# Query taps from the fourth half unit on computed by POOL, and router logits with the padded weights stationary in four output partition groups

## The chip, the cores and the metric

One core of a Trainium2 chip runs the whole kernel. The metric is the device time of one execution in microseconds (us), smaller is better. The number given for a kernel is the median of its runs. A profile is one further execution, with a time of its own.

## The reference

A transformer layer: a cross-attention on x (2 batches, 1024 tokens, 256 features) and a sparse mixture of experts.

```python
q, k, v = heads(x @ Wq), heads(x @ Wk), heads(x @ Wv)     # 16 heads of 16
attn = where(mask, 0, q @ k.T * scale)                     # causal mask
attn = conv3x3(attn, kernels)                              # one 3x3 kernel per batch and head
p = softmax(where(mask, -inf, attn))
x = x + (p @ v) @ proj_W + proj_b

for _ in range(2):                                         # LOOPS, on a layer norm of x
    zn = rmsnorm(z) * norm_w
    macro = softmax(zn @ w_macro.T)                        # 4 groups, the best 2 are kept
    micro = softmax(zn @ w_micro)                          # 2 experts per group, the best 1
    z = z + sum(combine[e] * (silu(zn @ w1[e].T) @ w2[e].T))   # 8 experts, 512 hidden
```

The 3x3 kernels come from a small network on the context.

## The kernel before

The kernel has three blocks. block1 makes q, k, v and the 3x3 kernels. block2 is the attention. block3 is the projection and the experts.

**block2.** The convolution over query and key positions is folded into the operands. Along queries it is three taps: for each of the three key shifts j, a filtered query qf[j] = sum over i of kernel[i, j] * q shifted by i - 1. Filtered queries against three shifted key rows then give convolved scores as one product of 48 rows. Each operand is split into a high part (rounded, fp32r) and its remainder (low part), for precision. All that is done per *half unit* n = 0 to 7. A unit u = n // 2 is 8 heads of one batch (128 partitions), a half is 512 query columns. For a half unit:

- `taps(n, steps)` on VectorE (DVE): nine steps. Three TENSOR_SCALAR (line 1133) and six SCALAR_TENSOR_TENSOR (line 1139) of 128x512, which multiply by a per-partition factor and add. They write qf and the partial sums q1a, q2a, q2b.
- `round_q(n)` on ScalarE (ACT, line 953): qhi = rounded qf, one cast of 128x1536.
- `low_parts(n)` on VectorE (line 1149): qlo = qf - qhi.
- `write_high(n)` and `write_low(n)` on the queue of SyncE (SP): qhi and qlo go to a scratch in DRAM; for an even n >= 2 write_low also writes the unit's khi and klo, which `round_keys(u)` on GpSimd (POOL, lines 896 and 898) has made.
- `prepare(n)` on POOL (lines 912 to 916): ten products and sums of 128x512, the terms `dprod` for the entries next to the diagonal, which the "diag" items sum on TensorE (PE).

The heads are worked on in groups of four, g = 0 to 7, one *stage* each. A stage has 12 slots (ITEMS): four with the first 512 queries (key tiles 0 to 3), eight with the second (key tiles 4 to 7, then 0 to 3). In each slot PE makes four heads' scores in two pairs (lines 1065, 1066, 1070), ScalarE takes the exponentials of a pair (line 962), and PE multiplies them with v one slot later (`weigh`, line 1085; four heads in four groups of 32 output partitions). Between the scores PE takes *ring items* (`ring_take`), which VectorE drains in the same order (`ring_give`), from three PSUM banks: the raw scores of the **next** group, of which VectorE takes the maximum ("max", lines 1032 and 1169, 1173), "diag" (line 1022; in odd stages, slots 3 and 9, 16 matmuls each), "turn" (line 1037, the maxima turned into a row, which then goes into the operand Q1 by a DMA of ScalarE's queue) and "out" (line 1042). The maxima of the next group start in slot 2.

Engines work through their own lists in order; a wait holds back all that is behind it. halves_of(g) = g + 2 says which half unit is made in stage g: VectorE does the nine steps between its ring items, in slots 0 to 2 (3 to 5 in stage 0), ScalarE rounds in slot 3 (6), VectorE does low_parts in slot 5 (8). So half units 2 to 7 are made in stages 0 to 5; 0 and 1 ahead of stage 0. SP's list of stage g: load_kq1(g+1), which waits for the end of stage g-1, and brings the keys K and the queries' first half Q1 of the next group (16 DMAs), load_q1_high(g+1), with write_high(n) ahead of it or behind it, write_ao(g-1, 1), load_q2(g+1, 0), load_vprev(g+1), write_low(n), write_ao(g, 0), and at the end load_q2(g+1, 1), which waits for the last scores of stage g. POOL's list: round_keys for even n, own_terms(g) (lines 926 to 933), prepare(n).

**block3.** 23 tiles of 128 sorted tokens per phase, four phases (2 loops, 2 batches), after a phase -1 that makes the projection and the first router. In a tile PE does hidden (line 1800), turn_x, turn_h, then the side items of the *next* phase's router, then outward of the tile two before (line 1822). The side items in a router: "x" (eight transposes each, tiles 10 and 11), "logits" (tile 12, lines 1756 to 1760), "counts", "slots". VectorE takes the logits out of PSUM in less_maximum (line 2043), ScalarE exponentiates them in the next tile's step, and VectorE ranks, counts and sorts. Logits before: for each of 8 token tiles and 2 chunks of features, the tile of xnT is loaded as the weights (128x128 f32) and 12 columns of the router `wr` are streamed, so 16 loads and 16 matmuls. Side items take the two PSUM banks misc[0] and misc[1] in turn.

Of the kernel before, what the change touches and what calls it, by code (L numbers as in the profile page):

```python
# [101 lines left out]
TAP_AT = 3  # L102


def halves_of(g):
    return g + 2 if g + 2 < 2 * NU else None
# [558 lines left out]
def block2(nc, sem, ident, qT, kT, vaug, vaug_t, kerP, consts, khi, klo, K, qs_d, ks_d, vrow_d, ao_d):  # L665
# [3 lines left out]
    with ExitStack() as ctx:  # L669
# [107 lines left out]
        def _(sp):  # L777
# [86 lines left out]
            for g in range(NG):  # L864
                n = halves_of(g)
                if 1 <= g < NG - 1:
                    load_kq1(g + 1)
                    if g % 2 and n is not None:
                        write_high(n)
                    load_q1_high(g + 1)  # L870
                    if g % 2 == 0 and n is not None:
                        write_high(n)
# [5 lines left out]
                if g == 0:  # L878
                    write_high(n)
                if n is not None:  # L880
                    write_low(n)
                write_ao(g, 0)
                if g + 1 < NG:
                    load_q2(g + 1, 1)
# [5 lines left out]
        def _(pool):  # L890
# [27 lines left out]

            def own_terms(g):
# [17 lines left out]
            for g in range(NG):  # L937
                n = halves_of(g)
                if n is not None and n % 2 == 0:
                    round_keys(n // 2)  # L940
                own_terms(g)
                if n is not None:
                    prepare(n)

        @block.scalar
        def _(act):
# [41 lines left out]
            for g in range(NG):  # L988
                for i in range(NI):
# [11 lines left out]
                    if i == TAP_AT * (1 + later(g)) and halves_of(g) is not None:  # L1001
                        round_q(halves_of(g))
# [112 lines left out]
        def _(dve):  # L1115
# [121 lines left out]
            for g in range(NG):  # L1237
                n, at = halves_of(g), TAP_AT * later(g)
                for i in range(NI):
# [6 lines left out]
                    steps = range(3 * (i - at), 3 * (i - at) + 3) if n is not None and 0 <= i - at < 3 else ()  # L1246
                    for m in range(max(len(items), len(steps))):
                        for it in items[m:m + 1]:
                            ring_give(it)
                        for step in steps[m:m + 1]:  # L1250
                            taps(n, [step])
                    if n is not None and i == at + 5:
                        low_parts(n)
# [185 lines left out]
def block3(nc, sem, ident, vkeep, x, ao_d, x1_d, xs_d, ys_d, proj_W, wrT, w1T, w2T, out):  # L1439
# [19 lines left out]
    with ExitStack() as ctx:  # L1459
# [5 lines left out]
        wr = sb("wr", [P, DC, NE12])  # L1465
# [63 lines left out]
        first_rows = sem("first_rows")  # L1529
# [15 lines left out]
        def items_at(ph, i):  # L1545
# [5 lines left out]
            if n < PH:  # L1551
                return {X_AT: [("x", n, 0, q) for q in range(2)], X_AT + 1: [("x", n, 1, q) for q in range(2)],
                        X_AT + 2: [("logits", n)], X_AT + 6: [("counts", n)], SLOTS_AT: [("slots", n)]}.get(i, [])
# [39 lines left out]
        def _(sp):  # L1593
# [3 lines left out]
            sp.dma_start(wr[:], wrT.rearrange("(c p) n -> p c n", p=P)).then_inc(small_in, 16)  # L1597
# [57 lines left out]
        def _(pool):  # L1655
            s = Steps(pool, pool_steps)
            for t, v in ((tri, 0.0), (onesb, 1.0)):
# [66 lines left out]
        def _(pe):  # L1724
            def take(it):
# [28 lines left out]
                elif kind == "logits":  # L1754
                    for q in range(2):
                        wait_drained(pe, ("x", n, 1, q))
                    for t in range(HT):
                        for c in range(DC):
# [583 lines left out]
```

## Time and profile before

| | us |
|---|---|
| median of 3 runs | 1102.61 |
| lowest, highest | 1100.21, 1104.45 |
| the profiled execution | 1096.23 |
| its span | 1094.5 |

| engine | busy us | share of the span |
|---|---|---|
| PE (matmul) | 923.3 | 84% |
| PEld (weight load) | 675.2 | 62% |
| DVE (VectorE) | 643.6 | 59% |
| ACT (ScalarE) | 420.6 | 38% |
| POOL (GpSimd) | 380.9 | 35% |

The attention lies at 161 to 620 us of the span, block3 behind it. A busy share is an average over stages with different limits, so the tables by stage and the engines' timelines say more. The profile also gives the clock that was granted to PE, as a share of 2.4 GHz: it has two levels, 1.0 and 0.5. A busy time of PE at the lower level is work that takes twice as long. Times of an instruction overlap those of its neighbours somewhat where an engine is pipelined. "[1.11 <-DVE mx L1169]" behind a line is the idle time ahead of it and what ended it.

### The profile page before, as it was taken

The numbers are of one execution on the slowest core, as the hardware profiler recorded it, in microseconds if no ns is written. First come the engines' busy times: TensorE is split into PE (matmuls) and PEld (weight loads), VectorE is DVE, ScalarE is ACT, GpSimd is POOL, SyncE is SP. The second block draws the span as 40 slices with busy tenths as digits, with TensorE's granted clock in tenths as the row PEclk, the third lists the DMA queues.
The fourth block names the chain that finished last, engine by engine and source line by source line (L and its number), as shares of the span: only waits on it lengthen the run. The fifth ranks groups of instructions, "written<-read, shape, count | busy, mean of one in ns | idle before, by whom it ended". The sixth has DMA issues, their size and how long they took to land. (4 is left out here: it accounts for less than half of the span.)

```text
span 1094.5 us, 17369 instructions
## 1 busy us (share of the span) xinstructions
PE 923.3 (84%) x5328; PEld 675.2 (62%) x5328; DVE 643.6 (59%) x1752; ACT 420.6 (38%) x739; POOL 380.9 (35%) x411
## 2 busy tenths in 40 slices
PE   4768449899999999999999643699999999999992
PEld 2456236455656565656565333588888888888892
DVE  6851555676668677766482068653646466465434
ACT  0423201233343334343445343255446446544441
POOL 6111290416041522323001100335465454647541
PEclk8777655587888879796999865699999999999997
DMA  7051242125162535444331293122134124414524
GB/s 269 28 164 39 78 153 70 59 103 174 57 204 86 150 102 145 145 117 136 99 96 35 81 341 135 34 88 97 55 121 140 59 68 141 141 54 142 173 68 135
DMA packets 89024, 125.39 MB, mean 115 GB/s; under 512 B 27619, under 2 KB 58086, under 8 KB 88806
## 3 DMA queue, kind: packets, MB, share of 16 engines
q1 hardware_dynamic: 79590, 99.97, 28.7%
q0 software_dynamic: 8832, 24.13, 6.4%
q8 instruction: 52, 0.85, 0.3%
q14 instruction: 38, 0.31, 0.1%
q10 hardware_dynamic: 512, 0.13, 0.1%
HBM read 82.62 MB, written 41.44 MB: 113 GB/s over the span
## 5 line engine op out<-in xcount | busy, mean ns | idle before, releaser
L962 ACT ACTIVATE Pt<-spair 128x1024 f32<-128x1024 f32 (+1 forms) x192 | 154.5, 811 | 283.6 <-PE spair L1070 213.8
L1032 PE MATMUL ring<-K,Q 96*128 96x256 f32 (+3 forms) x377 | 173.9, 487 | 26.0 <-DMA Q<-q_parts_scratch 18.1
L1169 DVE CUSTOM_DVE_ANT_0 ring<-ring,max_mask 128x512 f32<-128x512 f32 (+3 forms) x281 | 141.4, 527 | 57.3 <-PE ring L1032 55.3
L1065 PE MATMUL spair<-Q,K 97*128 97x512 f32 (+3 forms) x384 | 161.9, 422 | 5.8 <-issue 4.1
L1066 PE MATMUL spair<-Q,K 96*128 96x512 f32 (+3 forms) x384 | 150.2, 391 | 0.0
L1696 POOL DMA_INDIRECT y_tokens<-yo,y_row x92 | 97.4, 1059 | 119.5 <-ACT yo L1896 110.7
L1688 POOL DMA_INDIRECT xd<-x_tokens,x_row x92 | 100.8, 1096 | 108.3 <-DVE x_row L2163 81.4
L1032 PEld LDWEIGHTS ring<-K,Q 96*128 96x128 f32 x377 | 89.1, 245 | 73.5 <-DVE mx L1169 34.1
L2283 DVE TENSOR_TENSOR xTlo<-xb,xThi 128x256 fp32r<-128x256 f32 x92 | 39.0, 424 | 151.3 <-ACT xThi L1927 150.9
L926 POOL TENSOR_TENSOR esum<-e 128x32 f32<-128x32 f32 x8 | 2.0, 252 | 304.3 <-ACT e L975 187.4
L1065 PEld LDWEIGHTS spair<-Q,K 97*128 97x128 f32 x384 | 85.5, 223 | 36.1 <-issue 23.5
L1915 ACT ACTIVATE h<-hb 128x512 f32<-128x512 f32 x92 | 55.0, 598 | 106.1 <-PE hb L1800 106.1
L1085 PE MATMUL pv<-Pt,vaug 128*32 128x512 f32 (+3 forms) x768 | 94.2, 574 | 0.1
L1066 PEld LDWEIGHTS spair<-Q,K 96*128 96x128 f32 x384 | 85.5, 223 | 7.5
L1173 DVE TENSOR_REDUCE mx<-ring 128x1 f32<-128x512 f32 x96 | 66.1, 689 | 32.9 <-PE ring L1032 32.5
L1800 PE MATMUL hb<-w1hi,xThi 128*128 x184 | 61.6, 416 | 18.9 <-DVE xTlo L2283 15.9
L1070 PE MATMUL spair<-mask_k,identb 128*128 128x130 bf16 (+2 forms) x288 | 72.5, 252 | 0.0
L1822 PE MATMUL yb<-w2hi,hThi 128*128 x368 | 67.6, 306 | 1.6 <-ACT yo L1896 0.9
L2278 DVE TENSOR_TENSOR hTlo<-tb,hThi 128x512 fp32r<-128x512 f32 x92 | 63.6, 691 | 8.4 <-ACT hThi L1921 3.8
L1896 ACT COPY yo<-yb 128x256 f32<-128x256 f32 x92 | 34.4, 374 | 80.7 <-PE yb L1822 80.7
L1070 PEld LDWEIGHTS spair<-mask_k,identb 128*128 128x128 bf16 x288 | 31.7, 110 | 50.7 <-issue 47.5
L1800 PE MATMUL hb<-w1lo,xThi 128*128 x184 | 59.4, 405 | 0.0
(333 smaller groups left out, 1701.4 us busy)
## 6 DMA issues: line engine op xcount, KB each, us to landing
Q<-q_parts_scratch SPq DMA_DIRECT2D x256, 96.0 KB, 2.2
K<-k_parts_scratch SPq DMA_DIRECT2D x64, 192.0 KB, 3.5
yg<-y_tokens SPq DMA_DIRECT2D x32, 256.0 KB
q_parts_scratch<-qhi SPq DMA_DIRECT2D x8, 768.0 KB, 3.7
q_parts_scratch<-qlo SPq DMA_DIRECT2D x8, 768.0 KB, 3.7
w1lo<-in_w1T SPq DMA_DIRECT2D x8, 512.0 KB, 10.1
w2lo<-in_w2T SPq DMA_DIRECT2D x8, 512.0 KB, 9.7
x_tokens<-xn SPq DMA_DIRECT2D x4, 1024.0 KB, 4.4
```

The costliest lines, as they stand in the source:

```text
L962: nc.scalar.activation(Pt[:, n % 2, 2 * pair:2 * pair + 2, off:QB], spair[pair][:, :, off:QB], ACT.Exp).then_inc(p_ready, 1)
L1032: last = nc.tensor.matmul(bank[:, 0:hi - lo], Q1[0:MROW, slot, qt * P:(qt + 1) * P], K[0:MROW, slot, lo:hi], start=True, stop=True)
L1065: nc.tensor.matmul(bank[:, o:QB], K[:, slot, keys], Q1[:, slot, q0:q1], start=True, stop=False)
L1066: last = nc.tensor.matmul(bank[:, o:QB], K[0:MROW, slot, keys], Q2[:, qb, h, o:QB], start=False, stop=not masked)
L1070: last = nc.tensor.matmul(bank[:, a:b_], identb[:], mask_k[:, ma - kt * P:mb - kt * P], start=False, stop=True)
L1085: last = nc.tensor.matmul(pv[32 * h:32 * h + 32, off:QB], vaug[:, c0:c0 + 32], Pt[:, n % 2, h, off:QB], start=(kt == FIRST_KT[qb]), stop=( ...
L1169: nc.vector.tensor_tensor_reduce(bank[:, 0:width], bank[:, 0:width], max_mask[:, QB - diag:QB - diag + width], 1.0, -BIG, ALU.add, ALU.max ...
L1173: nc.vector.tensor_reduce(mx[:, h, col:col + 1], bank[:, 0:width], X, ALU.max).then_inc(ring_free, 1)
L1688: pool.indirect_dma_start(xd[:, n % XB, :], None, xs_d[ph % B], at, bounds_check=T - 1).then_inc(xd_in[n % XB], 16)
L1696: pool.indirect_dma_start(ys_d[ph % B], at, yo[:, n % SL, :], None, bounds_check=2 * T + NTILE * P - 1).then_inc(y_out[n % SL], 16)
L1800: last = nc.tensor.matmul(hb[n % 2][:], xT[a][:, n % 2, c * P:(c + 1) * P], w1[b_][:, c, bass.ds(at, F)], start=(m == 0), stop=(m == 3 * D ...
L1822: last = nc.tensor.matmul(yb[:], hT[a][:, n % 2, f * P:(f + 1) * P], w2[b_][:, f, bass.ds(at, D)], start=(m == 0), stop=(m == 3 * FC - 1))
```

## The change

In the attention, half unit 2 stays with VectorE in stage 0. Half unit 3 is made by POOL at the end of stage 0's list (after round_keys(1), now behind own_terms(0), and prepare(2)), rounded by ScalarE in slot 0 of stage 1, with low_parts in slot 1. Half units 4 to 7 are made by POOL in stages 1 to 4 (half_of(g) = g + 3), between own_terms (and round_keys) and prepare. ScalarE rounds them in slot 9, VectorE does low_parts in slot 11. [...] In SP's list write_high and write_low of half units 4 to 7 stand behind write_ao(g, 0) and ahead of load_q2(g+1, 1).

In block3 `wr` is padded with zeros to 32 columns (a memset on POOL, for which SP's load of it waits) and is the stationary operand: 8 matmuls of 256 token columns each into four groups of 32 output partitions. ScalarE copies the result (128x256) to `lgT`, and a second side item "logits_t", behind the outward of the same tile, transposes it in two pieces into PSUM; less_maximum reads it there.

```diff
@@ -100,10 +100,11 @@
-def halves_of(g):
-    return g + 2 if g + 2 < 2 * NU else None
+ROUND_AT = 9
+
+
+def half_of(g):
+    return g + 3 if 1 <= g and g + 3 < 2 * NU else None
@@ -862,24 +863,25 @@
             for g in range(NG):
-                n = halves_of(g)
                 if 1 <= g < NG - 1:
                     load_kq1(g + 1)
-                    if g % 2 and n is not None:
-                        write_high(n)
+                    if g == 1:
+                        write_high(3)
                     load_q1_high(g + 1)
-                    if g % 2 == 0 and n is not None:
-                        write_high(n)
+                if g == 1:
+                    write_low(3)
                 if g >= 1:
                     write_ao(g - 1, 1)
                 if g + 1 < NG:
                     load_q2(g + 1, 0)
                     load_vprev(g + 1)
                 if g == 0:
-                    write_high(n)
-                if n is not None:
-                    write_low(n)
+                    write_high(2)
+                    write_low(2)
                 write_ao(g, 0)
+                if half_of(g) is not None:
+                    write_high(half_of(g))
+                    write_low(half_of(g))
                 if g + 1 < NG:
                     load_q2(g + 1, 1)
             write_ao(NG - 1, 1)
@@ -916,6 +918,25 @@
                     nc.gpsimd.tensor_tensor(dp, dp, pa[:], ALU.add).then_inc(dprod_ready, 1)
                     pool.wait_ge(dprod_ready, 2 * n + kind + 1)
 
+            def taps(n):
+
+                u, half = divmod(n, 2)
+                t0 = half * QB
+                pool.wait_ge(qhi_ready, n)
+                pool.wait_ge(qlo_ready, n)
+                q = [ucol(qT, u, t0, i - 1) for i in range(3)]
+                k = [[kerP[:, u, 3 * i + j:3 * i + j + 1] for j in range(3)] for i in range(3)]
+                q_, a1, a2, b2 = tap_buffers(n)
+                mid = {0: (q_[:, 0, :], q_[:, 0, :]), 1: (a1, a1), 2: (a2, b2)}
+                for j in range(3):
+                    s.mark(nc.gpsimd.tensor_scalar(mid[j][0], q[2], k[2][j], None, ALU.mult))
+                for i, j in ((i, j) for i in (1, 0) for j in range(3)):
+                    src, dst = (mid[j][0], mid[j][1]) if i == 1 else (mid[j][1], q_[:, j, :])
+                    s.link(nc.gpsimd.tensor_scalar(pa[:], q[i], k[i][j], None, ALU.mult))
+                    s.link(nc.gpsimd.tensor_tensor(dst, src, pa[:], ALU.add))
+                pool.wait_ge(pool_steps, s.n)
+                pool.sem_inc(taps_done, 1)
+
             def own_terms(g):
 
                 b, h0, w = g // 4, GH * (g % 4), g % 2
@@ -935,11 +956,17 @@
             prepare(0)
             prepare(1)
             for g in range(NG):
-                n = halves_of(g)
-                if n is not None and n % 2 == 0:
-                    round_keys(n // 2)
                 own_terms(g)
+                if g == 0:
+                    round_keys(1)
+                    prepare(2)
+                    taps(3)
+                    prepare(3)
+                n = half_of(g)
                 if n is not None:
+                    if n % 2 == 0:
+                        round_keys(n // 2)
+                    taps(n)
                     prepare(n)
@@ -998,8 +1025,12 @@
                         own_exps(g)
                     if i == low_at(g) + 4 and g + 1 < NG:
                         place_max(g + 1, 0)
-                    if i == TAP_AT * (1 + later(g)) and halves_of(g) is not None:
-                        round_q(halves_of(g))
+                    if g == 0 and i == 2 * TAP_AT:
+                        round_q(2)
+                    if g == 1 and i == 0:
+                        round_q(3)
+                    if i == ROUND_AT and half_of(g) is not None:
+                        round_q(half_of(g))
@@ -1243,14 +1273,18 @@
                         own_scores(g)
                     if i == low_at(g) + 3 and g + 1 < NG:
                         finish_max(g + 1, 0)
-                    steps = range(3 * (i - at), 3 * (i - at) + 3) if n is not None and 0 <= i - at < 3 else ()
+                    steps = range(3 * (i - TAP_AT), 3 * (i - TAP_AT) + 3) if g == 0 and 0 <= i - TAP_AT < 3 else ()
                     for m in range(max(len(items), len(steps))):
                         for it in items[m:m + 1]:
                             ring_give(it)
                         for step in steps[m:m + 1]:
-                            taps(n, [step])
-                    if n is not None and i == at + 5:
-                        low_parts(n)
+                            taps(2, [step])
+                    if g == 0 and i == TAP_AT + 5:
+                        low_parts(2)
+                    if g == 1 and i == 1:
+                        low_parts(3)
+                    if i == NI - 1 and half_of(g) is not None:
+                        low_parts(half_of(g))
...
-        wr = sb("wr", [P, DC, NE12])
+        wr = sb("wr", [P, DC, 32])
+        lgT = sb("lgT", [P, T // 4])
...
@@ -1594,7 +1629,8 @@
             sp.dma_start(xn[:, 0:HT // 2, :], half_rows(ao_d, 0)[:, 0:HT // 2, :]).then_inc(first_rows, 16)
             sp.dma_start(xn[:, HT // 2:HT, :], half_rows(ao_d, 0)[:, HT // 2:HT, :]).then_inc(rows_in, 16)
             sp.dma_start(proj_w[:], proj_W.rearrange("(c p) n -> p c n", p=P)).then_inc(small_in, 16)
-            sp.dma_start(wr[:], wrT.rearrange("(c p) n -> p c n", p=P)).then_inc(small_in, 16)
+            sp.wait_ge(wr_cleared, 1)
+            sp.dma_start(wr[:, :, 0:NE12], wrT.rearrange("(c p) n -> p c n", p=P)).then_inc(small_in, 16)
...
+            nc.gpsimd.memset(wr[:], 0.0).then_inc(wr_cleared, 1)
@@ -1754,10 +1791,15 @@
                 elif kind == "logits":
                     for q in range(2):
                         wait_drained(pe, ("x", n, 1, q))
-                    for t in range(HT):
-                        for c in range(DC):
-                            last = nc.tensor.matmul(bank[:, t * NE12:(t + 1) * NE12], xnT[:, c, t * P:(t + 1) * P],
-                                                    wr[:, c, :], start=(c == 0), stop=(c == DC - 1))
+                    for c in range(DC):
+                        for j in range(4):
+                            last = nc.tensor.matmul(bank[32 * j:32 * j + 32, 0:T // 4], wr[:, c, :],
+                                                    xnT[:, c, j * T // 4:(j + 1) * T // 4], start=(c == 0),
+                                                    stop=(c == DC - 1))
+                elif kind == "logits_t":
+                    wait_drained(pe, ("logits", n))
+                    for f in range(2):
+                        last = nc.tensor.transpose(bank[:, f * P:(f + 1) * P], lgT[:, f * P:(f + 1) * P], ident[:])
@@ -1846,10 +1888,13 @@
                 if 1 <= n <= ALL:
                     turn_h(n - 1)
                 if n < ALL:
-                    for it in items_at(*divmod(n, NTILE)):
+                    items = items_at(*divmod(n, NTILE))
+                    for it in items[0:1] if ("logits_t", n // NTILE + 1) in items else items:
                         take(it)
                 if n >= 2:
                     outward(n - 2, expert_of(n - 2))
+                if n < ALL and ("logits_t", n // NTILE + 1) in items:
+                    take(items[1])
@@ -1879,6 +1924,12 @@
                         if first_use and n >= B:
                             act.wait_ge(squared, 3 * HT // 4 * (n - B + 1))
                         drained(nc.scalar.copy(xnT[:, c, q * 512:(q + 1) * 512], misc[k % 2][:]), it)
+                    if it[0] == "logits":
+                        k = index[it]
+                        act.wait_ge(misc_full, k + 1)
+                        if n:
+                            act.wait_ge(misc_full, index[("logits_t", n - 1)] + 1)
+                        drained(nc.scalar.copy(lgT[:], misc[k % 2][:, 0:T // 4]), it)
@@ -2037,10 +2088,11 @@
 
             def less_maximum(n):
 
-                it = ("logits", n)
+                it = ("logits_t", n)
                 i = index[it]
                 dve.wait_ge(misc_full, i + 1)
-                ins = eng.tensor_copy(lg[:], misc[i % 2][:, 0:HT * NE12].rearrange("p (t n) -> p t n", t=HT))
+                by_tile = misc[i % 2][:, 0:2 * P].rearrange("p (f j e) -> p f j e", f=2, j=4)[:, :, :, 0:NE12]
+                ins = eng.tensor_copy(lg[:].rearrange("p (j f) n -> p f j n", f=2), by_tile)
```

## Rows read from the trace of the kernel before

**Rows 1.** Busy time by stage (us, busy and count per engine, PEclk, DMA share, GB/s): stages 1, 2, 4, 6.

```profile
246.80:307.70 60.90, 58.78 (x319) 36.38 (x319) 42.12 (x123) 21.76 (x29) 20.26 (x16) 0.80 0.37 110
307.70:360.90 53.20, 51.05 (x287) 30.62 (x287) 39.21 (x116) 21.66 (x29) 16.86 (x14) 0.87 0.48 150
...
421.80:476.50 54.70, 52.17 (x287) 31.24 (x287) 39.98 (x116) 21.65 (x29) 16.63 (x14) 0.84 0.47 146
...
537.30:582.40 45.10, 44.65 (x288) 27.22 (x287) 30.89 (x105) 20.38 (x28) 3.71 (x4) 1.00 0.42 118
```

**Rows 2.** Busy time by stretch: stage 4's start and low part, and three short ones.

```profile
421.80:434.40 12.60, 10.07 (x69) 6.30 (x68) 8.04 (x21) 5.63 (x9) 4.76 (x5) 0.99 0.76 215
434.40:451.30 16.90, 16.90 (x66) 9.46 (x65) 11.96 (x34) 5.92 (x7) 11.87 (x10) 0.50 0.53 161
...
407.00:411.00 4.00, 4.00 (x15) 1.75 (x14) 1.81 (x5) 1.93 (x2) 0.00 (x0) 0.58 0.00 0
832.00:838.00 6.00, 4.65 (x29) 4.18 (x30) 5.23 (x16) 4.24 (x9) 2.85 (x3) 1.00 0.00 0
...
854.00:858.00 4.00, 4.00 (x18) 3.31 (x17) 0.31 (x2) 0.66 (x2) 1.33 (x2) 0.57 0.03 11
```

**Rows 3.** Timeline (start, us, what, idle before) of PE in stage 4, of VectorE in stage 6.

```profile
431.96 0.66 PE L1042 MATMUL ring<-ident,oT 128*128 128x128 f32 x4 [1.11 <-DVE mx L1169]
...
542.00 0.28 DVE L1178 COPY mrow<-ring 16x128 f32<-16x128 f32 x1 [5.73 <-PE ring L1037]
```

**Rows 4.** The chain that ended last (start us, us, what), at the first and the second router.

```profile
662.58 6.64 PE misc L1759 x32
...
754.11 3.48 PE misc L1759 x32
757.58 1.88 PE yb L1822 x12
```

**Rows 5.** Groups by line and form on POOL (count, busy us, mean ns, idle before).

```profile
L1709 POOL TENSOR_SCALAR xn<-z,sd 128x256 f32<-128x256 f32 x3 | 3.7, 1221 | 19.9 <-DVE sd L1980 19.9
...
L1711 POOL TENSOR_TENSOR xn<-xn,vkeep 128x256 f32<-128x256 f32 x3 | 2.2, 740 | 0.2
```

**Rows 6.** Timeline of POOL in stage 1: own_terms starts, two of prepare, round_keys.

```profile
254.71 0.25 POOL L926 TENSOR_TENSOR esum<-e 128x32 f32<-128x32 f32 x1 [32.40 <-ACT e L975]
...
261.92 1.27 POOL L914 TENSOR_TENSOR dprod<-dprod,pa 128x512 f32<-128x512 f32 x1
263.27 1.27 POOL L915 TENSOR_TENSOR pa<-q2a,kT 128x512 f32<-128x512 f32 x1
...
272.22 1.04 POOL L896 CAST khi<-kT 128x1028 fp32r<-128x1028 f32 x1
273.34 2.40 POOL L898 TENSOR_TENSOR klo<-kT,khi 128x1028 fp32r<-128x1028 f32 x1
```

**Rows 7.** Timeline of VectorE in stage 0, of ScalarE in stages 1 and 6.

```profile
231.11 1.75 DVE L1149 TENSOR_TENSOR qlo<-qf,qhi 128x1536 fp32r<-128x1536 f32 x1
...
248.94 0.58 ACT L971 COPY oT<-pv 128x512 f32<-128x512 f32 x1
...
293.79 1.02 ACT L962 ACTIVATE Pt<-spair 128x1024 f32<-128x1024 f32 x1 [1.32 <-PE spair L1066]
...
573.34 1.02 ACT L962 ACTIVATE Pt<-spair 128x1024 f32<-128x1024 f32 x1 [1.81 <-PE spair L1066]
```

**Rows 8.** Timeline of SP's queue at the end of stage 5, of PE in stage 6.

```profile
533.80 3.58 SPq L831 DMA_DIRECT2D Q<-q_parts_scratch  x8
...
542.50 0.30 PE L1032 MATMUL ring<-K,Q 96*128 96x128 f32 x1 [0.23 <-DMA Q<-q_parts_scratch]
```

**Rows 9.** Timeline of PE in stage 2 and in block3, of VectorE at the first router.

```profile
320.01 0.64 PE L1085 MATMUL pv<-Pt,vaug 128*32 128x256 f32 x8
...
749.61 1.04 PE L1742 MATMUL misc<-ident,xn 128*128 128x128 f32 x8
...
669.25 0.26 DVE L2043 COPY lg<-misc 128x96 f32<-128x96 f32 x1 [2.03 <-PE misc L1759]
```

More of the change, by code:

```diff
@@ L1237, in _ @@
             for g in range(NG):
-                n, at = halves_of(g), TAP_AT * later(g)
                 for i in range(NI):
@@ L1528, in block3 @@
         ln_var, ln_std, rms_var, rms_std = (sem(n) for n in ("ln_var", "ln_std", "rms_var", "rms_std"))
-        first_rows = sem("first_rows")
+        first_rows, wr_cleared = sem("first_rows"), sem("wr_cleared")
         root_ready, pool_scaled = sem("root_ready"), sem("pool_scaled")
@@ L1552, in items_at @@
                 return {X_AT: [("x", n, 0, q) for q in range(2)], X_AT + 1: [("x", n, 1, q) for q in range(2)],
-                        X_AT + 2: [("logits", n)], X_AT + 6: [("counts", n)], SLOTS_AT: [("slots", n)]}.get(i, [])
+                        X_AT + 2: [("logits", n), ("logits_t", n)], X_AT + 6: [("counts", n)], SLOTS_AT: [("slots", n)]}.get(i, [])
             return []
```

## The prediction

> **What bounds the kernel now.** I read the page's clock row first, then the busy table cut at the attention stages, then the engines' timelines. The attention runs eight stages of twelve slots (161 to 620 us). PE is busy nearly throughout, so its time is its work over its clock. Stages 1 to 5 take 53.2 to 60.9 us at a mean clock of 0.80 to 0.87 (1, 3 and 5 are alike); stage 6, the one with the same score and maximum work but no taps, takes 45.1 us at 1.00 [rows 1]. In stage 4 PE is busy 10.07 of its first 12.6 us, and then 16.9 us run at 0.50, the lower level (1.2 of 2.4 GHz) [rows 2]. The missing time is PE waiting for a ring bank while VectorE does taps: a tap sits between two maxima, and PE waits 1.11 us for the maximum behind it [rows 3]. So stage 4 against stage 6 is 9.6 us, of it 2.5 us idle (12.60 - 10.07) and 7.1 us from the clock. Odd stages also carry two diag items of 16 matmuls of 8 columns. In the FFN PE is the chain again; each router after the first puts 3.48 us of logits on it [rows 4].
>
> **The change: taps removed from VectorE.** Stages 1 to 5 lose nine tap steps each. low_parts (1.75 us) moves to the end of slot 11, for stages 1 to 4; behind it VectorE idles 5.73 us before the turn of stage 6 [rows 3], so it costs nothing by itself. Without that cover it would delay the maxima by its 1.75 us. Worth: stages 2 and 4 go from 53.2 and 54.7 toward 45.1, if the clock stays high. Odd stages lose the bubbles (2 us of the 2.5) but keep the diags. I expect their clock to fall still, because it is at 0.58 in 407 to 411, right after the second diag, where no tap is near [rows 2].
>
> **The change: taps on POOL.** Per half unit 9 multiplies and 6 adds of 512 columns, each followed by a wait for itself. An add starts every 1.35 us (263.27 after 261.92): 6 x 1.35 = 8.1 us [rows 6]. A POOL TENSOR_SCALAR with a per-partition factor is shown only at 256 columns: 1.22 us, three times [rows 5]. Bounds for 512: 1.5 us, if a column more costs what it does in the cast (1.04 us for 1028, so 1.0 ns at most) [rows 6], and 2.4 us if all of it scales. A tensor_tensor's slope, (1.27 - 0.74)/256 = 2.07 ns [rows 5, 6], gives 1.75. I take 1.6, between the two slopes that rows show, rather than a third one of twice as much. Multiplies: 9 x (1.6 + 0.08) = 15.1. Taps: **23.2 us** (22.3 to 30.4).
> By a page of the Trainium skill (GPSIMD Engine Reference, section 4.1 Engine selection) a one-input operation on GpSimd is roughly line-rate; the row at 256 columns speaks against it. An estimate by that page would be 9 x 0.7 + 8.1 = 14.4 us, and nothing would wait for POOL.
>
> Who waits. In stage 0 taps(3) begin when low_parts(2) ends, at 231.11 + 1.75 = 232.9 [rows 7], and end at 256.1. ScalarE comes to round_q(3) in slot 0 of stage 1, when turn_out ends at 249.5 [rows 7], and all exponentials are queued behind it: the next runs at 256.1 + 1.5 = 257.6, **8.2 us late**. Against it 2 us of bubbles go. Stage 1: +6. POOL then has prepare(3) and own_terms(1), 17.5 us (254.71 to 272.22), round_keys(2), 3.5 us (to 275.74) [rows 6], and taps(4): done at 256.1 + 17.5 + 3.5 + 23.2 = 300.3, where ScalarE ends slot 9 at 294.8 + 6 = 300.8 [rows 7], so no second wait. In stages 2 to 4 POOL starts 7.9 us in (254.71 - 246.8), has own_terms (17.5 less ten products of 1.3: 4.5 us) and ends the taps 35.6 us in, 39.1 with keys; slot 9 ends 34.2 us in (571.5 - 537.3) [rows 7] plus what the stage is late by: covered. round_q is as long as the 1.5 us above and fits in the 1.81 us gap ahead of slot 10 [rows 7]. Whether POOL beside them slows the maxima no row here prices; VectorE has 14 to 19 idle us in each of these stages [rows 1]: 0, at most 1 us a stage.
>
> **SP's queue.** write_low(n) now stands ahead of load_q2(g+1, 1) and so of load_kq1(g+2), and waits for low_parts. Before, the eight Q2 issues start at 533.80, the K loads follow them, and PE waits 0.23 us for their data in slot 2 of stage 6 [rows 8], so there is no slack. After: the last maximum ends some 1.1 us behind that start (at 534.9), low_parts take to 536.7, a write has one issue (0.5 us, as a Q2 load's), Q2 from 537.2: **3.4 us late**. For n = 4 and 6 the keys' two writes (1.1 us of issue) stand there too: 4.5 us. The writes are 0.77 MB, and 1.8 MB with keys; at the 0.215 MB per us of a stage's first stretch [rows 2] that would be 3.6 and 8.4 us. Issue and bytes overlap; I take 3.4 and 4.5, upper end 8. This hits stages 2 and 4 (4.5) and 3 and 5 (3.4).
>
> Sum of the attention: stage 1 +6; stage 2 45.1 + 4.5 - 53.2 = -3.6; stage 3 -2 + 3.4 = +1.4; stage 4 49.6 - 54.7 = -5.1; stage 5 +1.4. Together **0 us**. Stages 0, 6, 7 don't change; round_keys(1) moves into POOL's idle time.
>
> **Logits.** 16 weight loads and 16 matmuls of 12 columns become 8 of 256 columns, in two rounds of four output groups. The kernel has such rounds: pv, 4 x 256 columns, 0.64 us; four transposes take 1.04 us [rows 9]. Two rounds and two transposes: 1.8 us for 3.48, so -1.7 for three routers. ScalarE's copy to lgT runs under PE's outward and stands ahead of result, which waits for that outward anyway. VectorE's less_maximum comes after 1.3 + 1.88 (an outward, at most [rows 4]) + 0.5 = 3.7 us instead of 3.48, where VectorE is idle: 0. The clock falls right after a router's logits (0.57 in 854 to 858 [rows 2]: 3.4 us low, 1.7 lost): I count one such fall back. First router: 6.64 us at the low level [rows 4]; 3.4 after, but VectorE has other work until 2.03 us before the end of it [rows 9], and ScalarE now waits for PE ahead of four weight casts: -1.6. Together 5.1 + 1.7 + 1.6 = **-8 us** (-4 to -11). SP's wait for the memset of wr: 0, since POOL does it first and SP has three issues ahead; uncovered it would be a fraction of a us.
>
> **Total**: -8 to -9 us. The profiled execution was 1096.2 (span 1094.5, 1.7 around it) and gives 1087.5; the median is 1102.6, 6.4 above it, and I predict against the median: **1094 us**.
>
> **Rivals.**
> A, forecast: the K loads' late arrival idles PE but the clock stays high in stages 2 and 4. For it: in the FFN PE idles 1.35 of 6 us at a clock of 1.00 (832 to 838) [rows 2]. Against: the new idle is longer. Chance 0.35.
> B, **slower**: in slot 2 of stages 2 and 4 PE idles the 4.5 us and the clock falls as after today's 2.5 us of idle time [rows 2]. Price 7.1 each: +14 on A, 1108. It decides once that one wait is enough to bring the level down. 0.2.
> C, the clock falls less: without bubbles the first diag's fall in stages 3 and 5 shrinks, or the loads are late by less. An odd stage has a mean of 0.80 [rows 1], so 24 us of it run low, some 4 of them after the second diag. Two stages with 20 us less at half speed: -20 on A, 1074. For it: stage 6. Against: the diag itself. 0.25.
> D, **slower**: POOL's multiply scales with its columns (2.25 us or more). Taps are 29 us: stage 1 waits 6 us more, and taps(4) end at 312 where slot 9 ends at 306.6: 5.5 more; in stages 2 and 4 the taps end 41.5 us in against 38.7, so 2.8 + 1.5 each. +20 on A, 1114. It decides from about 1.9 us a multiply. 0.15.
> E, the logits bring nothing, because a stall takes their place (PE waits for lgT, or ScalarE's order costs an exp): A + 8, 1102. 0.05.
>
> **Range and chances.** B and D lie at the top, C at the bottom; 1068 to 1112 leaves out some of D and the low end of C. Faster by over 0.5% (under 1097; about what a measurement of this kernel tells from no change): most of A (0.29), C, a little else: 0.56. Within: rest of A, half of B, E: 0.21. Slower: half of B and D: 0.23.
>
> **What would show it.** POOL TENSOR_SCALAR of 128x512 near 1.6 us; ScalarE idle some 7 us ahead of the qhi cast at the start of stage 1; PE waiting 3 to 5 us for the DMA of Q in slot 2 of stages 2 to 5; no long wait of ScalarE in slot 9; stages 2 and 4 near 50 us at a clock above 0.95, 3 and 5 near 61; logits at 1.3 us on PE. Wrong if the clock stays high in the odd stages (C), falls in the even ones (B), or multiplies are over 1.9 us (D).

## The result, and the profile after

| | before | changed |
|---|---|---|
| median us | 1102.9 (20 runs) | 1114.4 (20 runs) |
| lowest, highest | 1087.8, 1125.8 | 1103.4, 1134.6 |
| profiled execution: span | 1094.5 | 1108.6 |

The changed kernel is **slower**: ratio 1.0113 [1.0075, 1.0151]. (Ratios leave out the executions that took over 1.5% longer than the fastest of their kernel, so they need not equal the ratio of two medians, and the profiles of no_taps and fourth_next_stage below are of such longer executions, so a fall of the clock in one of their stages need not be in the ratio.) In this profile the attention's stages 1 to 6 take 360.8 us, where they took 335.6: 25.2 us more. Stage 0 takes 1.5 less, and from stage 7 to the end it is 502.2 us for 512.1: 9.9 less.

The busy table of the changed kernel (us, share, instructions):

```profile
PE 909.2 (82%) x5272; PEld 661.3 (60%) x5272; DVE 620.6 (56%) x1707; ACT 422.9 (38%) x743; POOL 487.2 (44%) x487
```

VectorE lost 23 us of work and POOL took 106 more; PE's busy time fell by 14.1, and its idle time grew by twice as much (span less busy: 199.4 for 171.2). Busy time by stage, 1 to 6, as in [rows 1], and of two of the stretches at the lower level of the clock:

```profile
245.60:312.40 66.80, 60.21 (x319) 37.52 (x319) 39.09 (x110) 23.23 (x30) 63.48 (x47) 0.77 0.36 105
312.40:369.70 57.30, 47.55 (x287) 29.27 (x287) 35.70 (x111) 21.93 (x29) 38.20 (x30) 0.91 0.44 139
369.70:438.80 69.10, 63.62 (x319) 40.57 (x319) 35.24 (x110) 21.96 (x29) 40.70 (x31) 0.73 0.33 100
438.80:497.10 58.30, 49.14 (x287) 29.89 (x287) 33.88 (x107) 21.90 (x28) 37.51 (x29) 0.88 0.48 136
497.10:561.40 64.30, 59.81 (x319) 37.37 (x319) 32.77 (x112) 20.60 (x28) 3.54 (x4) 0.79 0.36 104
561.40:606.40 45.00, 44.60 (x287) 27.14 (x287) 30.87 (x105) 20.33 (x27) 3.76 (x4) 1.00 0.43 118
321.50:331.80 10.30, 6.54 (x30) 4.62 (x30) 2.59 (x10) 1.20 (x2) 10.04 (x8) 0.52 0.87 251
376.10:406.90 30.80, 27.70 (x117) 18.99 (x117) 13.26 (x48) 6.39 (x10) 28.18 (x21) 0.51 0.48 138
```

Read length less PE busy, and PE busy against that of a stage at 1.00. Stage 2 has 9.75 us idle (2.15 before) and 47.55 busy (51.05 before; 44.60 in stage 6). So the tap bubbles went and the clock loses less than before, 2.9 us for 6.4, but a new idle time of 7.6 us more than eats it. Stage 4 is alike: 9.16 idle, 4.5 lost to the clock, a part of it in a second low stretch from 468 to 471, behind a wait of 1.03 us for a maximum. Stage 3 loses on both: 5.5 idle, and 4.8 us more busy time than stage 1 had before [rows 1]. What PE waits for between stages 1 and 6 (what, total us, times, longest), and one such wait:

```profile
PE ring L1063 <- DMA Q<-q_parts_scratch: 24.7, 4, 7.9
PE spair L1096 <- ACT Pt L989: 6.9, 2, 6.6
PE ring L1063 <- DVE mx L1200: 3.0, 5, 1.0
```

```profile
325.26 0.45 PE L1063 MATMUL ring<-K,Q 96*128 96x128 f32 x1 [7.92 <-DMA Q<-q_parts_scratch]
```

The four are 7.92, 4.57, 7.8 and 4.5 us, in slot 2 of stages 2 to 5, where before it was 0.23 in the like place [rows 8]. SP's queue at the end of stage 1, and the same eight Q2 issues at the end of stage 2:

```profile
311.97 0.52 SPq L789 DMA_DIRECT2D q_parts_scratch<-qlo  x1
312.54 0.62 SPq L792 DMA_DIRECT2D k_parts_scratch<-khi  x1
313.20 1.00 SPq L793 DMA_DIRECT2D k_parts_scratch<-klo  x1
314.30 5.72 SPq L832 DMA_DIRECT2D Q<-q_parts_scratch  x8
...
369.54 4.47 SPq L832 DMA_DIRECT2D Q<-q_parts_scratch  x8
```

The eight issues took 3.58 us [rows 8]; behind the writes they take 5.72 (with keys) and 4.47 (without). ScalarE at the start of stage 1, POOL's taps of half unit 3, and POOL's group of the multiply:

```profile
254.61 1.47 ACT L980 CAST qhi<-qf 128x1536 fp32r<-128x1536 f32 x1 [6.30 <-POOLq L938]
```

```profile
231.85 1.57 POOL L932 TENSOR_SCALAR qf<-qT,kerP 128x512 f32<-128x512 f32 x1 [9.29 <-DVE qlo L1180]
...
253.24 1.26 POOL L936 TENSOR_TENSOR qf<-q2b,pa 128x512 f32<-128x512 f32 x1
```

```profile
L935 POOL TENSOR_SCALAR pa<-qT,kerP 128x512 f32<-128x512 f32 x30 | 47.0, 1568 | 2.5
```

In the experts, PE at the second router, to [rows 4] (at the third router, from 869.50 on, the two take the same 1.07 and 0.38 us); and the clock of the stretch behind the second router's logits, then of that behind the third's, to [rows 2]:

```profile
777.91 1.07 PE L1796 MATMUL misc<-xnT,wr 128*32 128x256 f32 x16
...
780.45 0.38 PE L1802 MATMUL misc<-ident,lgT 128*128 128x128 f32 x2
```

```profile
778.00:782.00 4.00, 4.00 (x36) 3.12 (x37) 2.11 (x7) 1.46 (x4) 1.22 (x2) 1.00 0.20 66
...
874.00:878.00 4.00, 2.88 (x22) 2.56 (x21) 1.42 (x5) 3.95 (x7) 1.49 (x2) 1.00 0.20 66
```

The theory from these: **the writes of qhi, qlo and the keys, put ahead of load_q2 in SP's queue, delay the next stage's operands, and PE's wait for them also brings the clock down.** The rivals: POOL's load itself, beside VectorE and the DMAs, is the cause; or only ScalarE's waits for POOL are.

### The profile page after: what moved, and what is told of

The parts are those of the page before. It is cut to its first block and busy times, and to the rows that moved or that the text cites. A ratio compares the mean times of both kernels' runs of the same rounds, so it can differ in the third digit from the quotient of the medians.

```text
span 1108.6 us, 17303 instructions
## 1 busy us (share of the span) xinstructions
PE 909.2 (82%) x5272; PEld 661.3 (60%) x5272; DVE 620.6 (56%) x1707; ACT 422.9 (38%) x743; POOL 487.2 (44%) x487
## 5 line engine op out<-in xcount | busy, mean ns | idle before, releaser
L1725 POOL DMA_INDIRECT xd<-x_tokens,x_row x92 | 100.6, 1094 | 107.1 <-DVE x_row L2215 80.2
L1864 PE MATMUL yb<-w2lo,hThi 128*128 x368 | 59.0, 283 | 0.0
```

The costliest lines, as they stand in the source:

```text
L1725: pool.indirect_dma_start(xd[:, n % XB, :], None, xs_d[ph % B], at, bounds_check=T - 1).then_inc(xd_in[n % XB], 16)
L1864: last = nc.tensor.matmul(yb[:], hT[a][:, n % 2, f * P:(f + 1) * P], w2[b_][:, f, bass.ds(at, D)], start=(m == 0), stop=(m == 3 * FC - 1))
```

## The experiments

**The two halves apart.** taps_only has the changed attention with the old experts, logits_only the reverse.

> The change's attention with the logits of before. My theory: the attention alone makes the changed kernel slower. Its six stages 1 to 6 took 360.8 us in the changed kernel against 335.6 before, so this one should be some 22 to 25 us slower than before (ratio about 1.021). Rival: the loss is in both parts or comes from their meeting, then the ratio is under 1.015.

> The logits of the change with the attention of before. My theory: 8 to 11 us faster than before (ratio about 0.991), from some 1.7 us less per later router, the clock's fall behind the logits gone in two of them, and 1.6 us at the first. Rival: what the first part lost hid the second, and the logits give under 4 us.

| | median us (runs) | ratio | stages 1 to 5, us |
|---|---|---|---|
| taps_only | 1136.2 (5) | 1.0387 [1.0350, 1.0424] | 69.7, 63.4, 65.5, 63.4, 67.2 |
| logits_only | 1088.9 (10) | 0.9903 [0.9848, 0.9958] | 62.4, 53.2, 60.9, 54.7, 61.0 |

The attention loses and the logits gain, so both signs hold, but not the sizes: 1.0387 x 0.9903 is 1.029, and both together measured 1.011. (The two were measured beside the kernel before and not beside the changed one.) taps_only's stages 2 and 4 (windows):

```profile
306.90:370.40 63.50, 55.44 (x287) 33.69 (x287) 34.76 (x107) 21.99 (x29) 37.26 (x29) 0.78 0.41 125
...
435.90:499.30 63.40, 55.74 (x287) 33.93 (x287) 34.69 (x107) 21.95 (x28) 37.25 (x29) 0.76 0.42 125
```

The attention's program is the same as in the changed kernel, and the waits are nearly too (24.2 us in 5, the longest 7.3), but PE's busy time is 55.4 and 55.7 us for 47.6 and 49.1. How long the clock stays low behind the same wait is not fixed by the wait. What sets it, no run here shows.

**The writes back behind the loads.** loads_first:

```diff
@@ SP's list, against the changed kernel
                     load_kq1(g + 1)
-                    if g == 1:
-                        write_high(3)
+                    if 1 <= g <= 5:
+                        write_high(g + 2)
                     load_q1_high(g + 1)
-                if g == 1:
-                    write_low(3)
+                if 1 <= g <= 5:
+                    write_low(g + 2)
...
                 write_ao(g, 0)
-                if half_of(g) is not None:
-                    write_high(half_of(g))
-                    write_low(half_of(g))
```

> The changed kernel with SP's writes of half units 4 to 7 moved behind the loads of the next K and Q (into the next stage, as for half unit 3); POOL, ScalarE and VectorE as changed. My theory: the late K loads are what idles PE in slot 2 of stages 2 to 5 (4.6 and 7.9 us, 24.7 in all) and what brings the clock down there. Then these waits fall under 1 us each, stages 2 and 4 take 45 to 47 us at a clock of 1.00, and the kernel is 30 to 45 us faster than the changed one (about 1070 to 1080, ratio to before 0.97 to 0.98). Rival: POOL's longer work is what slows the attention, through the port that it shares or through late results; then PE's waits move but stages 2 and 4 stay above 53 us, and the ratio stays at 1.00 or above.

Measured: 1079.8 us (4 runs), 0.9890 [0.9813, 0.9966]. Stages 1 to 5: 68.3, 46.0, 57.4, 50.8, 57.4. Its stages 2 to 5, its waits of PE, SP's queue at the end of stage 1, ScalarE's wait for POOL, and in stage 5 the first diag and the stretch behind it:

```profile
317.90:363.90 46.00, 44.61 (x287) 27.20 (x287) 33.02 (x103) 21.76 (x29) 36.25 (x27) 1.00 0.58 173
363.90:421.30 57.40, 56.90 (x319) 35.41 (x319) 37.58 (x114) 21.72 (x28) 43.78 (x34) 0.82 0.41 120
421.30:472.10 50.80, 47.58 (x288) 28.72 (x287) 34.24 (x107) 21.84 (x29) 37.59 (x29) 0.93 0.51 157
472.10:529.50 57.40, 56.97 (x319) 35.44 (x319) 32.75 (x112) 20.37 (x27) 3.70 (x4) 0.82 0.40 120
```

```profile
PE ring L1060 <- DMA Q<-q_parts_scratch: 5.0, 7, 1.5
```

```profile
314.39 3.59 SPq L832 DMA_DIRECT2D Q<-q_parts_scratch  x8
```

```profile
ACT qhi L977 <- POOLq L935: 3.3, 1, 3.3
```

```profile
481.50 1.90 PE L1050 MATMUL ring<-sumsel,dprod 128*128 128x8 f32 x16
486.00:500.00 14.00, 14.00 (x52) 7.81 (x51) 7.47 (x28) 4.17 (x5) 0.00 (x0) 0.50 0.67 198
```

With POOL as busy as in the changed kernel, the long waits are gone and stages 2 to 5 take 211.6 us instead of 249.0. This is the main cause, shown by one edit. The second rival, ScalarE's waits for POOL, is left for stage 1 alone: there ScalarE still waits 3.3 us, and the stage stays at 68. Stage 4 missed the expected 45 to 47 us: PE waits 1.51 us twice, and the clock is low for some 5 us behind the second wait (440.37). Odd stages keep a clock of 0.82. In stage 5 the clock falls behind each diag while PE is busy without a gap (486 to 500 above, and again at 516, behind the second diag at 512.15), so this part goes with the diags; no run leaves them out.

**Half unit 3 rounded later** as well, in slot 1 instead of 0, low_parts in slot 3 (loads_first_round3_later).

> As loads_first, and ScalarE rounds half unit 3 in slot 1 of stage 1 instead of slot 0, and VectorE does its low_parts in slot 3. My theory: the 6.3 us that ScalarE waits for POOL ahead of all exponentials in stage 1 (6.6 us of PE) shrink to 0 to 2, so 4 to 8 us faster than loads_first. Rival: the wait only moves one slot on, under 2 us of gain.

Measured: 1073.3 us (4 runs), 0.9828 [0.9765, 0.9890]. ScalarE's wait fell to 1.2 us, but PE still waits 3.2 us for ScalarE's exponentials, and stage 1 is 69.8 us, with the clock low for 37.5 us from 248.4 on. So moving the wait doesn't repair stage 1; the interval overlaps that of loads_first.

**Is it POOL's load?** pool_taps_left_out: in POOL's taps(n), behind its two waits, `if n > 3: pool.sem_inc(taps_done, 1); return`. Half units 4 to 7 are then not filtered; half unit 3 is.

> The changed kernel with POOL's 15 instructions left out for half units 4 to 7 (they are not filtered; half unit 3 is). My theory: POOL's work is not what slows stages 2 to 5, so the waits for K and Q stay at 4 to 8 us each and the kernel stays within 1% of the changed one, ratio to before 1.00 to 1.02. Rival (POOL's load slows the others): 20 us or more are gained and the ratio falls to 0.99 or less.

Measured: 1114.3 us (4 runs), 1.0163 [1.0091, 1.0235], no faster than the changed kernel with its 1.0113 [1.0075, 1.0151]. Waits of PE:

```profile
PE ring L1066 <- DMA Q<-q_parts_scratch: 24.8, 5, 7.9
PE spair L1099 <- ACT Pt L992: 6.6, 1, 6.6
```

POOL's busy time in stage 4 is 15.7 us instead of 37.5, the waits are the same, and stages 2 to 5 take 245.2 us where they took 249.0. POOL's load as the main cause falls.

**The waits without any POOL tap.** writes_late is the kernel before, VectorE's taps and all, with only low_parts and the writes of half units 4 to 7 late:

```diff
@@ against the kernel before
-                    if g % 2 == 0 and n is not None:
-                        write_high(n)
...
-                if n is not None:
+                if n is not None and g < 2:
                     write_low(n)
                 write_ao(g, 0)
+                if n is not None and g >= 2:
+                    if g % 2 == 0:
+                        write_high(n)
+                    write_low(n)
...
-                    if n is not None and i == at + 5:
+                    if n is not None and i == (at + 5 if g < 2 else NI - 1):
                         low_parts(n)
```

> The kernel before, taps on VectorE, with only the lateness added: for half units 4 to 7 low_parts in slot 11, and the writes between write_ao(g, 0) and load_q2(g+1, 1). They now come at the ends of stages 2 to 5, ahead of stages 3 to 6. My theory: PE waits 4 to 8 us for Q in slot 2 of stages 3 to 6; stage 6, which has no taps and took 45.1 us at a clock of 1.00, takes 52 to 58 with a clock fall; the whole is 20 to 30 us slower than before, ratio about 1.022. Rival: without POOL's longer work the transfers catch up, waits stay under 2 us, ratio under 1.01.

Measured: 1139.7 us (4 runs), 1.0367 [1.0298, 1.0436]. PE waits 8.16, 7.10, 7.70 and 8.85 us in stages 3 to 6. Stage 6 has no taps and no diags, and ran at 1.00 in 45 us in both kernels; here its wait, its low stretch, what follows, and the whole:

```profile
581.06 0.44 PE L1034 MATMUL ring<-K,Q 96*128 96x128 f32 x1 [8.85 <-DMA Q<-q_parts_scratch]
```

```profile
576.40:607.10 30.70, 26.04 (x106) 16.58 (x107) 12.62 (x46) 6.13 (x9) 2.23 (x2) 0.50 0.53 147
607.10:631.80 24.70, 24.70 (x153) 15.02 (x152) 18.90 (x58) 10.15 (x12) 0.00 (x0) 1.00 0.10 27
567.30:631.80 64.50, 55.64 (x287) 34.01 (x287) 32.18 (x109) 20.55 (x27) 3.53 (x4) 0.76 0.36 103
```

With one wait the stage is 19.5 us longer (64.5 - 45.0; 52 to 58 us in all were expected): 8.5 more idle and 11.0 more busy time, PE being busy from the end of the wait to the end of the low stretch. The level falls at 576.4, inside the wait (572.2 to 581.1), in a stage without taps, diags or POOL's taps. This is the clearest case of a wait for the loads that brings the clock down.

**Bytes or issues?** keys_after_loads takes only the keys' two writes out of write_low and puts them behind load_q1_high(g+1) of the next stage, for n = 4 and 6.

> The changed kernel, only the two writes of the keys (1.03 MB) of half units 4 and 6 moved from the end of stages 1 and 3 into stages 2 and 4, behind the loads. It splits the wait in slot 2. My theory (bytes in the queues, not only SP's issue time, set the wait): the waits of stages 2 and 4 fall from 7.9 us to the 4.6 us of stages 3 and 5, that is by 3.3 us, where the issue of two writes is 1.1 us. Rival (issue alone): they fall by 1.1 to 1.7 us, to 6.2 or more.

Measured (one execution): 1109.7 us. SP's queue at the end of stage 1, and PE's waits:

```profile
312.12 0.52 SPq L789 DMA_DIRECT2D q_parts_scratch<-qlo  x1
312.74 4.40 SPq L836 DMA_DIRECT2D Q<-q_parts_scratch  x8
```

```profile
PE ring L1069 <- DMA Q<-q_parts_scratch: 19.4, 5, 4.7
```

The waits of stages 2 and 4 fall from 7.9 and 7.8 to 4.4 and 4.7, by some 3.3 us, as the theory of bytes had it. The two key issues take 1.8 of it (312.54 to 314.30 in the changed kernel), and the eight Q2 issues behind them are 1.3 shorter (5.72 - 4.40). So in this execution a write costs its successors more than its own issue: the issues behind it are slower too. Whether by its bytes or by the number of its transfers, this run can't tell. Of the 6.6 us of waits saved the two stages gain 2.9: stage 2 takes 59.4 us for 57.3, at a mean clock of 0.80, and stage 4 takes 53.3 for 58.3, at 0.94. The shorter waits still let the clock fall.

**What the taps cost VectorE's stages before.** no_taps is the kernel before without VectorE's taps in stages 1 to 5; half units 3 to 7 are not filtered.

> The kernel before with VectorE's nine tap steps left out in stages 1 to 5 (half units 3 to 7 are not filtered; all else, the order of writes and loads too, stays). It measures what taking the taps from VectorE is worth by itself. My theory: stages 2 and 4 take 45 to 46 us at a clock of 1.00, stages 1, 3 and 5 take 56 to 58, because the diags still bring the clock down: 25 to 30 us faster than before, ratio 0.975. Rival: without taps the odd stages' clock holds as well, then they take 50 to 52 and the ratio is under 0.965.

Measured: 1087.2 us (4 runs), 0.9876 [0.9794, 0.9958]. Its stages 1 to 4, and PE's wait for the same maximum in stages 2 and 4:

```profile
245.80:303.40 57.60, 56.74 (x319) 35.36 (x319) 35.93 (x112) 21.73 (x28) 19.15 (x16) 0.82 0.39 116
303.40:357.10 53.70, 50.35 (x287) 31.15 (x287) 36.05 (x106) 21.71 (x29) 17.23 (x14) 0.87 0.48 149
357.10:415.30 58.20, 56.48 (x319) 34.94 (x319) 35.92 (x109) 21.73 (x28) 19.20 (x16) 0.82 0.40 118
415.30:463.60 48.30, 44.76 (x287) 27.24 (x287) 34.80 (x106) 21.72 (x29) 17.24 (x14) 1.00 0.53 165
```

```profile
324.59 0.38 PE L1032 MATMUL ring<-K,Q 96*128 96x256 f32 x1 [1.68 <-DVE mx L1169]
436.50 0.38 PE L1032 MATMUL ring<-K,Q 96*128 96x256 f32 x1 [1.70 <-DVE mx L1169]
```

Less came than expected (1.2% for 2.5%). In this profile stage 2 keeps its fall without a tap, and odd stages gain 2.6 to 3.3 us and no more. Stages 2 and 4 are idle for nearly the same time (3.4 and 3.5 us) and wait equally long for the same maximum, yet the clock falls behind the wait in stage 2 and not in stage 4. So a short gap does not settle whether it falls. All taps off VectorE, free of charge, are worth about 1.2% (0.4 to 2.1).

**Half unit 3 back on VectorE.** third_by_vector is loads_first with half unit 3 made in stage 1 by VectorE, as before: nine steps in slots 0 to 2, round_q(3) in slot 3, low_parts(3) in slot 5. In POOL's list prepare(3), which needs half unit 3, moves from stage 0 to behind own_terms(1). It ran twice.

> As loads_first, but half unit 3 is made by VectorE in stage 1 as before the change (round_q in slot 3, low_parts in slot 5), and POOL makes half units 4 to 7 only. My theory: stage 1, 68 us in loads_first against 60.9 before, is long because of the wait for POOL's half unit 3; it goes back to 60 to 63, and the kernel is 5 to 8 us faster than loads_first, ratio about 0.98. Rival: POOL now ends half unit 4 after slot 9, ScalarE waits there, and nothing is gained.

> The same kernel as third_by_vector, beside fourth_next_stage on one chip, so that the two are compared with more runs: ratio to before 0.970 to 0.980.

Measured: 1070.8 us (4 runs), 0.9745 [0.9667, 0.9822], and 1077.5 (5 runs), 0.9781 [0.9742, 0.9820]. Stage 1, which was to fall to 61, is 68.0 and 66.6. Its window, that of stage 2, and the reason, on POOL at the start of taps(4) and on ScalarE in slot 9 (first run):

```profile
245.60:313.60 68.00, 63.61 (x319) 39.14 (x319) 44.30 (x116) 22.99 (x29) 53.53 (x40) 0.75 0.36 102
313.60:359.10 45.50, 44.74 (x287) 27.21 (x287) 34.86 (x105) 21.77 (x29) 37.76 (x29) 1.00 0.56 171
```

```profile
278.51 1.58 POOL L929 TENSOR_SCALAR qf<-qT,kerP 128x512 f32<-128x512 f32 x1 [4.01 <-DVE qlo L1177]
...
301.25 1.47 ACT L977 CAST qhi<-qf 128x1536 fp32r<-128x1536 f32 x1 [5.93 <-POOLq L935]
```

The stage is no longer late at its start, and POOL is later: it can start taps(4) only when VectorE has ended low_parts(3), which stand in slot 5 now, and waits 4.0 us for them. It ends taps(4) 55.5 us after the stage's start, where it was 50.1 in loads_first, and ScalarE is in slot 9 before that; PE waits 2.3 us for the exponentials behind it. The wait moved from half unit 3 to half unit 4.

**Half unit 4 rounded in the next stage.** fourth_next_stage adds to it:

```diff
@@ ScalarE and VectorE, against third_by_vector
+                    if g == 2 and i == 0:
+                        round_q(4)
-                    if i == ROUND_AT and half_of(g) is not None:
+                    if i == ROUND_AT and g > 1 and half_of(g) is not None:
                         round_q(half_of(g))
...
+                    if g == 2 and i == 1:
+                        low_parts(4)
-                    if i == NI - 1 and half_of(g) is not None:
+                    if i == NI - 1 and g > 1 and half_of(g) is not None:
                         low_parts(half_of(g))
```

> As third_by_vector, and half unit 4 is rounded in slot 0 of stage 2 instead of slot 9 of stage 1, its low_parts in slot 1. My theory: the 5.9 us that ScalarE waits for POOL in stage 1 go, stage 1 falls from 68 to 60 to 62 us, and the kernel is 4 to 8 us faster than third_by_vector, ratio to before about 0.968. Rival: stage 1 is long because the clock is low in it whatever ScalarE does; then it stays above 64.

Measured: **1073.3 us (6 runs), 0.9706 [0.9654, 0.9759]**, the lowest ratio of all, and better than both kernels. Its stages 1 to 3 in the profile (1082.9 us, the longest of the six):

```profile
238.50:299.50 61.00, 59.02 (x319) 36.45 (x319) 42.18 (x117) 21.75 (x29) 48.25 (x37) 0.80 0.37 110
299.50:348.40 48.90, 46.25 (x287) 27.61 (x287) 37.65 (x104) 22.94 (x30) 45.06 (x34) 0.97 0.54 164
348.40:406.10 57.70, 57.05 (x319) 35.23 (x319) 35.20 (x114) 21.73 (x28) 40.86 (x31) 0.82 0.40 119
```

ScalarE waits for POOL nowhere, and stage 1 is at 61.0, as expected. Stage 2 gives back 3.4 of the 7 us. In this execution stage 6 takes 55.1 us: behind a wait of 1.89 us for the loads the clock is low for 20 us. Against third_by_vector the intervals overlap, so this last step isn't told apart from nothing by the times; against the kernel before, the whole is 2.4 to 3.5% faster, of which the logits alone gave 1.0% in logits_only.

## Why the prediction was wrong

The forecast was 1094 us, faster; it came out at 1114, slower. The idle time of the FFN on which case A rested [rows 2] is this one, in the kernel before:

```profile
833.35 0.72 PE L1800 MATMUL hb<-w1hi,xThi 128*128 x2 [1.44 <-DVE xTlo L2283]
```

By the steps of the prediction:

- **POOL's taps** (23.2 us, a multiply at 1.6): held. The multiply takes 1.57 us, half unit 3 takes 22.7 (231.85 to 254.5). From 1.22 us at 256 columns [rows 5] the slope is 1.4 ns per column on some 0.9 us. Rival D, the multiply that scales, fell. The estimate by the Trainium skill (GPSIMD Engine Reference, section 4.1 Engine selection), by which a one-input operation runs roughly at line rate, gave 14.4 us and no wait for POOL; this case's trace disagrees, with 22.7 us and a wait of 6.3.
- **ScalarE's wait in slot 0 of stage 1** (+6 us): held in place and cause, and in size partly by luck. The cast starts at 254.61, PE waits 6.6 us where 8.2 were counted, and PE's busy time, counted as unchanged, is 1.4 longer, so that the stage is 66.8 for 60.9. No second wait in slot 9, as worked out: POOL ends taps(4) at 298.7, 1.4 us before the cast.
- **The loads are late** (4.5 us in stages 2 and 4, 3.4 in 3 and 5): right in place and cause, too small. It is 7.9, 4.6, 7.8 and 4.5. The term that was mis-sized is the sum by issue time alone, "issue and bytes overlap; I take 3.4 and 4.5, upper end 8". In stages 2 and 4 the upper end was the value: the eight Q2 issues behind the writes take 5.72 us where 3.58 was counted. It adds 3.4 + 1.2 + 3.3 + 1.1 = 9 us.
- **Case A, that the clock stays high in stages 2 and 4**: this is the step that failed. It rested on a stretch of the FFN that idles 1.35 of 6 us at 1.00 [rows 2]. That is one gap of 1.44 us, and says nothing of one of 4.5. The clock falls at each of these waits. Even stages lose 2.9 and 4.5 us by it in this profile, 10.8 and 11.1 in that of taps_only. Rival B, at 0.2, named the mechanism, its place and the sign, and gave 1108: with the waits of their measured length, 6.7 us more in its two stages, it would have given 1115. That this is near is partly luck, since its price of 7.1 us a stage is above the 2.9 and 4.5 of this profile, and it left out the odd stages. The 1114 of rival D is luck altogether: its cause was not there.
- **Odd stages** (+1.4 us each, their clock as before): failed for the same reason in stage 3, which is 8.2 us longer, 4.6 of it busy time, since the wait's low stretch (376.1 to 406.9) runs into that of the first diag (386.2). Stage 5 is 3.4 longer, only 0.9 of it busy time. C (the diags' falls shrink without bubbles) did not come: even where no long wait was left, in loads_first, stage 3 is busy for 56.9 us instead of 59.0, where C counted some 10 us a stage.
- **Stage 6 as the measure** (stages 2 and 4 "toward 45.1" without bubbles): held once the loads were first (46.0 in loads_first, 45.5 in third_by_vector), but not always: no_taps has stage 2 at 53.7, loads_first stage 4 at 50.8, and fourth_next_stage has stage 6 itself at 55.1.
- **Logits** (-8 us, -4 to -11): the sign held. The ratio of logits_only is worth 10.7 us, with an interval from 4.6 to 16.7, so the times don't tell it from the 8 of the forecast. In the profiles the experts are 9.9 us shorter here and 13.8 in logits_only, over the upper bound of 11. PE's part is 1.45 us (1.07 + 0.38) for 3.48, so 2.0 instead of 1.7. Both clock falls behind the second and the third router are gone, of 1.7 each; one was counted. At the first router the logits reach VectorE 3.4 us earlier in logits_only (83.5 us after stage 7's start, 86.9 before), not 1.6. That is 6.1 + 3.4 + 3.4 = 12.9. In the changed kernel they reach it 1.0 earlier (85.9). Rival E fell: PE waits 0.6 us for lgT, once.

Forecast for the attention: 0; measured: +25, since stage 1's +6 was foreseen and the gains of stages 2 and 4 that were to pay for it didn't come. Against the forecast of stages 2 to 5 the miss is 25.3 us: 9 of it longer waits for the loads, 13 clock (2.9 + 4.6 + 4.5 + 0.9), and the rest short idle times.

**What stays open**: why the low stretch behind the same wait is 10 us in one program and much longer in another, and with it why both changes together cost 1.1% and not the 2.9% of the two ratios; why one gap of 1.7 us is followed by a fall and an equal one is not; and what the odd stages would be without their diags.

## What to carry to other kernels

Before moving a write in a queue, ask which loads stand behind it and who waits for them: here a write cost them its issue and, through slower issues behind it, about as much again. Price a new wait of TensorE as long as those seen here (4.4 to 8.9 us) with a fall of its clock on top, from the trace's own low stretches, unless a row shows a gap of that length at full clock. And when a wait is removed, look for the next one due: here it moved from half unit 3 to 4 and was gone only when that one was moved too.

## What the hardware showed that I had not expected

- One wait of 8.85 us was followed by the lower clock for 26 more us of nearly continuous matmuls (581.06 to 607.1): 11 us lost beside the wait, 1.0% of that kernel's span. The Trainium skill (TensorE: Matmul & The Clock Gate, Part 1) has the lower level as the default that activity lifts, and the ramp as under 1% of a typical span. Here a single fall is at that mark, and writes_late, with four such waits, is 3.7% slower.
- Nearly the same wait in the same attention program left 2.9 us of clock loss in one profile and 10.8 in another.
- Two equal gaps of 1.68 and 1.70 us, in the same place of two stages of no_taps, were followed by the lower clock for some 13 us and by no fall.
- The issue of eight loads on SP's queue took 3.58, 4.40, 4.47 or 5.72 us, depending on what stood ahead of it.
- Behind a router's 16 weight loads with 12 columns each the clock was at 0.57 [rows 2]; behind 8 loads with 256 columns each, the same product, it stayed at 1.00.
